# Wider bias columns, filler matmuls in the last batch, two stores on the scalar queue and one sum placed earlier, in a two-stage attention kernel

**Profile.** The page is one execution under the profiler, slowest core; times in us unless marked ns, Lnnn a source line. Parts: engine busy times, 40 slices in busy tenths (PEclk is TensorE's granted clock), DMA queues, the critical chain, the costliest instruction groups (busy, mean ns, idle before and its releaser), DMA issues.

```text
span 227.7 us, 8101 instructions
## 1 busy us (share of the span) xinstructions
PE 213.6 (94%) x3192; PEld 187.0 (82%) x3192; DVE 163.9 (72%) x471; ACT 132.2 (58%) x321; POOL 59.2 (26%) x88
## 2 busy tenths in 40 slices
PE   7899999989999999999999999999999999984981
PEld 7547989878998899889989898899889989873960
DVE  5699565756975797579758885789568856896480
ACT  2465733268646865496739672877378746735240
POOL 7500150010641064105420443034311443002000
PEclk9999758999999999999999999999999999996796
DMA  6962420232002430242024212422220221020004
GB/s 181 368 131 73 91 42 0 92 104 44 0 27 102 99 48 17 112 103 36 15 106 111 36 23 92 118 35 31 92 92 8 38 92 46 6 36 12 3 0 92
DMA packets 41759, 15.69 MB, mean 69 GB/s; under 512 B 35344, under 2 KB 37392, under 8 KB 41744
## 3 DMA queue, kind: packets, MB, share of 16 engines
q1 hardware_dynamic: 40352, 13.58, 23.1%
q10 hardware_dynamic: 1392, 1.90, 2.3%
HBM read 5.51 MB, written 2.10 MB: 33 GB/s over the span
## 4 chain that ended last, share of the span: by engine, by line
PE 83%; DVE 7%; ACT 3%; issue 3%; POOL 1%; POOLq 0%; DVEq 0%; ACTq 0%
PE bank L1046 52%; PE bank L1114 7%; PE bank L1136 7%; PE bank L1290 4%; PE bank L1145 3%; DVE moments L661 1%; PE bank L1189 1%; PE bank L1070 1%; ACT kv L445 1%; PE bank L1214 1%; PE bank L1458 1%; PE bank L1432 1%; PE bank L1228 1%; ACT xn L427 1%; DVE kv L721 1%
## 5 line engine op out<-in xcount | busy, mean ns | idle before, releaser
L445 ACT ACTIVATE kv<-bank,head_scale 128x256 f32<-128x256 f32 x64 | 25.1, 475 | 13.8 <-PE bank L1114 13.7
L434 ACT ACTIVATE k_v<-bank 128x512 f32<-128x512 f32 x32 | 19.1, 596 | 20.1 <-PE bank L1046 17.9
L334 POOL TENSOR_TENSOR xt_lo<-xn,xn_hi 128x256 fp32r<-128x256 f32 x14 | 13.1, 960 | 59.3 <-DVE xn_hi L713 59.3
L721 DVE TENSOR_TENSOR kv<-bank,block_mask 128x512 f32<-128x512 f32 x32 | 20.5, 683 | 0.9 <-PE bank L1114 0.9
L1136 PE MATMUL bank<-kv,q 64*32 64x128 f32 x1024 | 19.3, 283 | 1.1 <-ACT q L438 1.1
L348 POOL TENSOR_TENSOR rstd<-var_eps,minus_half 128x4 f32<-128x4 f32 x8 | 8.2, 1021 | 39.6 <-DVE var_eps L702 39.6
L1114 PE MATMUL bank<-v_wide,k_v 64*32 64x128 f32 x1024 | 18.4, 273 | 0.0
L460 ACT ACTIVATE o_hi<-bank 128x256 fp32r<-128x256 f32 x30 | 12.8, 507 | 9.5 <-PE bank L1145 9.3
L1136 PEld LDWEIGHTS bank<-kv,q 64*32 64x32 f32 x1024 | 14.9, 108 | 3.3 <-issue 1.6
L1046 PE MATMUL bank<-o_hi,wout_hi 128*128 128x256 f32 x60 | 16.9, 282 | 0.0
L1046 PE MATMUL bank<-o_lo,wout_hi 128*128 128x256 f32 x60 | 16.8, 279 | 0.0
(11 more groups left out here) (244 smaller groups left out, 676.6 us busy)
## 6 DMA issues: line engine op xcount, KB each, us to landing
v_wide<-k_v SPq DMA_DIRECT2D x61, 64.0 KB, 1.9
x_blk<-in_x_dram SPq DMA_DIRECT2D x56, 32.0 KB, 2.0
x_kept<-x_chan SPq DMA_DIRECT2D x7, 256.0 KB, 2.3
x_res<-x_kept SPq DMA_DIRECT2D x7, 256.0 KB, 2.3
out_dram<-y_blk SPq DMA_DIRECT2D x56, 32.0 KB, 1.5
wqkv_in<-in_L_conv_w_qkv_dram SPq DMA_DIRECT2D x2, 384.0 KB, 6.7
wqkv_in<-in_L_conv_w_qkv_dram ACTq DMA_DIRECT2D x2, 384.0 KB, 7.7
wl<-in_L_conv_Wk_dram ACTq DMA_DIRECT2D x1, 256.0 KB, 3.4
```

Source lines behind the costliest of these rows:

```text
L334: pool.tensor_tensor(turn_to(xt_lo[:, c, :]), turn_from(xn[0][:, c, :]), turn_from(xn_hi[0][:, c, :].bitcast(FP32)), ALU.subtract)
L434: act.activation(k_v[:, axis, :, t, :], src[:, :].rearrange("p (i d) -> p i d", i=2), ACT.Copy).then_inc(kv_taken, 1)
L445: last = act.activation(kv[axis][:, 1, :, :, :, head // 2, own].rearrange("p t c s e -> p (t c s) e"), kv_bank[1][:, :].rearrange("p (a e) ...
L721: last = dve.tensor_tensor(kv[axis][:, 0, :, :, :, pair, :].rearrange("p t c s e -> p (t c s) e"), kv_bank[0][:, :].rearrange("p (a e) -> ...
```

**Starting point.**

- time, median of 3 runs: 229.9 us (228.83 to 230.45)
- the profiled execution: 230.14 us, of which its span 227.7 us
- busy: PE, DVE, ACT, POOL: 213.6 (94%), 163.9 (72%), 132.2 (58%), 59.2 us (26%)
- mean granted PE clock over the span: 0.955 of full speed
- chain that ended last: PE 83%, DVE 7%, ACT 3%, issue 3%, POOL 1%

**Reference program.**

```
x = x + L0(gn(x))   # 16 heads, linear attention (no softmax) along columns and along rows
x = x + L1(gn(x))   # softmax attention along rows and along columns, with a distance penalty
gn: 32 groups of 8 channels per image, mean and variance over tokens and the group's channels

L1: q = x Wq^T + bq; k = x Wk^T + bk; v = x Wv^T + bv
    r_attn = softmax(q.k along a row    - gw * (i-j)^2);  c_attn = the same along a column
    out = (r_attn v + c_attn v) Wo^T + bo
```

**Change tried.** Five edits.

1. The bias vector of each fold matmul is broadcast to 56 columns (`SPREAD`), so that each of these 14 matmuls writes 56 equal columns instead of one. `take_columns` reads every 56th column.
2. `keep_busy(7)` ahead of the last `group_mean`, `keep_busy(4)` ahead of the last `group_variance`, `keep_busy(4)` ahead of the last `transpose_weights`, and `keep_busy(6)` behind it.
3. The wait for the folded value weights (`r_split`) moves from the end of the prologue's `project(0)` to the first `project_values` of each iteration; the wait for `fold_split` there goes.
4. The two stores of the last batch are issued by ACT, behind its last copies, instead of by SP behind batch 6's stores.
5. `final_sum(6)` on DVE stands between the two last softmax tiles instead of behind them.

```diff
+SPREAD = 56
+        def folded(i):
+            return fold_bank[:, i * SPREAD:(i + 1) * SPREAD]
...
             store_y(LAST - 1)
-            for t in range(TT):
-                sp.wait_ge(last_y_ready, t + 1)
-                sp.dma_start(out_dram[LAST, t * P:(t + 1) * P, :], y_last[:, t, :]).then_inc(stored, 16)
             sp.wait_ge(stored, 16 * (BLOCKS * LAST + TT))
...
                 act.activation(at_last[:, t, :], last_at_bank[t][:, 0:TOKENS], ACT.Copy).then_inc(last_at_taken, 1)
+            for t in range(TT):
+                act.wait_ge(last_y_ready, t + 1)
+                act.dma_start(out_dram[LAST, t * P:(t + 1) * P, :], y_last[:, t, :]).then_inc(stored, 16)
...
-                const(dve.tensor_copy(r_col[:, :], fold_bank[:, DIM:DIM + CC]))
+                const(dve.tensor_copy(r_col[:, :], fold_bank[:, 0:CC * SPREAD:SPREAD]))
...
             for t in range(TT):
+                if t == 1:
+                    final_sum(LAST - 1, bank[5])
                 dve.wait_ge(last_exp, t + 1)
...
-            final_sum(LAST - 1, bank[5])
             turn_y(LAST - 1)
...
             def project_values(b, t):
+                if t == 0:
+                    pe.wait_ge(r_split, 2)
...
-                        pe.matmul(fold_bank[:, DIM + 2 * i + m:DIM + 2 * i + m + 1], wl1[:, weight, e, m * P:(m + 1) * P],
-                                  bias_in[:, vector, e:e + 1], start=(e == 0), stop=(e == CC - 1))
+                        pe.matmul(folded(CC * i + m), wl1[:, weight, e, m * P:(m + 1) * P],
+                                  bias_in[:, vector, e:e + 1].broadcast_to([P, SPREAD]), start=(e == 0), stop=(e == CC - 1))
...
                 project_q(b + 1, 1)
-                if not has_prev:
-                    pe.wait_ge(fold_split, 2)
-                    pe.wait_ge(r_split, 2)
...
             pe.wait_ge(vp_lo_done, TT * LAST)
+            keep_busy(7)
             group_mean(LAST)
+            keep_busy(4)
             group_variance(LAST)
+            keep_busy(4)
             transpose_weights(LAST - 1, bank[4])
+            keep_busy(6)
```

More of the change, by code:

```diff
@@ L865, in take_columns @@
                 dve.wait_ge(fold_ready, 2)
-                const(dve.tensor_copy(r_col[:, :], fold_bank[:, DIM:DIM + CC]))
-                dve.tensor_copy(c1[:, :], fold_bank[:, DIM + CC:DIM + 2 * CC]).then_inc(bias_step, 1)
-                dve.tensor_copy(s0[:, :], fold_bank[:, DIM + 2 * CC:DIM + 2 * CC + 1]).then_inc(bias_step, 1)
-                dve.scalar_tensor_tensor(bias_col[:, :], fold_bank[:, DIM + 3 * CC:DIM + 4 * CC], 2.0, bias_in[:, 3, :], ALU.mult, ALU.add
+                const(dve.tensor_copy(r_col[:, :], fold_bank[:, 0:CC * SPREAD:SPREAD]))
+                dve.tensor_copy(c1[:, :], fold_bank[:, CC * SPREAD:2 * CC * SPREAD:SPREAD]).then_inc(bias_step, 1)
+                dve.tensor_copy(s0[:, :], fold_bank[:, 2 * CC * SPREAD:2 * CC * SPREAD + 1]).then_inc(bias_step, 1)
+                dve.scalar_tensor_tensor(bias_col[:, :], fold_bank[:, 3 * CC * SPREAD:4 * CC * SPREAD:SPREAD], 2.0, bias_in[:, 3, :], ALU.mult, ALU.add
                                          ).then_inc(bias_step, 1)
@@ L1213, in fold_columns @@
                     for e in range(CC):
-                        pe.matmul(fold_bank[:, DIM + 2 * i + m:DIM + 2 * i + m + 1], wl1[:, weight, e, m * P:(m + 1) * P],
-                                  bias_in[:, vector, e:e + 1], start=(e == 0), stop=(e == CC - 1))
+                        pe.matmul(folded(CC * i + m), wl1[:, weight, e, m * P:(m + 1) * P],
+                                  bias_in[:, vector, e:e + 1].broadcast_to([P, SPREAD]), start=(e == 0), stop=(e == CC - 1))
             def fold_scalar():
                 for e in range(CC):
-                    pe.matmul(fold_bank[:, DIM + 2 * CC:DIM + 2 * CC + 1], bq_rep[:, e, :], bias_in[:, 1, e:e + 1],
+                    pe.matmul(folded(2 * CC), bq_rep[:, e, :], bias_in[:, 1, e:e + 1].broadcast_to([P, SPREAD]),
                               start=(e == 0), stop=(e == CC - 1))
@@ L1227, in fold_row @@
                     for e in range(CC):
-                        last = pe.matmul(fold_bank[:, DIM + 3 * CC + m:DIM + 3 * CC + m + 1], wo_t[:, e, m * P:(m + 1) * P],
-                                         bias_in[:, 2, e:e + 1], start=(e == 0), stop=(e == CC - 1))
+                        last = pe.matmul(folded(3 * CC + m), wo_t[:, e, m * P:(m + 1) * P],
+                                         bias_in[:, 2, e:e + 1].broadcast_to([P, SPREAD]), start=(e == 0), stop=(e == CC - 1))
                 last.then_inc(fold_ready, 1)
```

**Effect.** Run time went down by 3.1%.

The changed kernel took 222.84 us, the median of 4 runs (222.01 to 225.01); the kernel before, measured beside it, took 230.18 (4 runs, 228.83 to 231.91). The ratio is 0.969, with a 95% interval of 0.960 to 0.979. The profiled execution took 223.22 us, its span 221.0. Over the faster runs only, no edit made alone is clearly faster than no edit, so these are judged by the stretches of their profiles.

What follows compares the result with a forecast made beforehand. PE was taken to bound the kernel, busy 94% of the span, with two stretches at reduced clock. The terms 4.2 + 0 - 0.1 + 1.9 + 1.1 = 7.1 us took 230.14 to 223.0, range 221.7 to 225.4.

Steps and rivals of the forecast that it cites:

- the fold: Prologue: 56-column instructions leave the clock at 2.4 GHz after 26 us, so `o_lo` begins 4.2 us earlier.
- the fillers: Epilogue: fillers keep the clock at 2.4 GHz from first `t` matmul to first score; 1.9 us won, 0.1 lost to overshoot.
- The moved wait: Loop's start: queries waited 1.13 us for ACT's copy of q, so moving the `r_split` wait gains 0.
- The end: After the last softmax: earlier `final_sum` gives 0.2 us, ACT issuing the last two stores 0.9; together 1.1.
- the first: Rival, prologue: the first slow stretch is shortened, not removed; 224.1 to 225.2 us, chance 0.20.
- third rival: Prologue: the first slow stretch stays whole, PE being already busy; 227.2 us, chance 0.15.
- second rival: End: landing of the eight small-row stores, not their issue, sets the end; the 0.9 falls away, 223.9 us, chance 0.07.
- fourth: Rival, epilogue: fillers run at 1.2 GHz, 5.1 us late; 234.1 us without the fold's gain, 229.9 with it, chance 0.03.

Runs made afterwards that it cites:

- the one profile with the long issue: The kernel before with only the last two stores issued by ACT and batch 6's sum between the softmax tiles; 228.64 us, median of 10 runs.

**Why the prediction came out right.**

The total was forecast at 223.0 us and came at 222.84. Its two large terms, the fold and the fillers, were right in mechanism and size, but two misses cancelled in the total, and that they did was luck.

**The fold: right, for an execution in which the clock falls.** Predicted 4.2 us, 4.09 measured. Its steps held: DVE bound the sequence, took the columns 10.59 us after the first mask (10.76 by the prediction) and began `o_lo` after 14.70 (14.56). An instruction of the fold cost 0.117 us rather than the 0.111 predicted. All seven profiles with 56 columns have 14.71 to 14.94. Of those with one column three have the whole sag (18.80, 18.81, 19.21), one a short one (16.07, with the edit of the wait alone) and one none (14.73). What the prediction missed is that the sag was no fixed property of the kernel before. It was worked out from one execution; over all runs, edit 1 alone was worth 2.7 us in the median, while in the changed kernel the return to one column cost 4.6. That difference is not settled: four of edit 1's ten runs took 228.3 to 230.5, and none of these was profiled. Their mean granted clocks are on record, 0.971 once and 0.979 three times, where the profiled run has 0.978 and the profiled before, with both sags, 0.955. So none of them holds both sags whole, and what made them longer is not shown; a late rise at the start, which this mean doesn't count, would be one candidate.

**The moved wait: this step failed.** "At the loop's start PE's queries waited 1.13 us for ACT's copy of q, not for the folded weights": the wait was for the folded weights. A releaser in the trace is the event that came last before the wait ended, and ACT's fourth copy ended at 50.75 beside queries that began at 50.74. What the queries need is the third copy. In ACT's timeline of the kernel before, the third and the fourth:

```profile
38.53 0.63 ACT L438 ACTIVATE q<-bank 128x512 f32<-128x512 f32 x1
...
50.14 0.61 ACT L438 ACTIVATE q<-bank 128x512 f32<-128x512 f32 x1
```

The third had ended at 39.16, eleven microseconds before the queries. The last part of the folded weights, `wvo_lo`, ended at 50.08, 0.66 ahead of them:

```profile
49.93 0.15 DVE L877 TENSOR_TENSOR wvo_lo<-r_col,wvo_hi 128x4 fp32r<-128x4 f32 x1
```

In the five profiles with the wait ahead of the loop the stretch from `o_lo` to the queries takes 11.80 to 11.92 us, in the eight without it 10.72 to 10.76. The step is worth 1.1 to 1.2 us instead of 0; putting `r_split` back alone returns 1.08 of the 1.19. Of the 1.02 us of PE's idle time with the wait put back, 0.47 lies ahead of the release and 0.55 behind it; what the latter is, no run tells.

**The fillers: right.** Predicted 1.9 less 0.1; measured 1.78 plus 0.06. The 4.12 us that the prediction started from was read off the chain; in PE's timeline the same stretch is 3.98, and what is left of it, 2.20, lies near the predicted 2.25 (no row shows the 0.15 allowed there for the first weight load; 2.20 leaves 0.11 beside the 18 units). Nothing overshot: the fillers of the profile end where the next matmul was due. The clock stayed up through 207 to 214.

**The end: 0.3 more than predicted.** 0.92 was predicted for the stores and 1.09 measured (0.32 in the one profile with the long issue). The sum between the softmax tiles gave 0.32, where 0.2 was predicted; the profile of the fillers alone, with no sag in this stretch either, has 6.71 us from score to turn, against 6.28, so up to 0.43.

**The misses that cancelled.** The terms add up to 8.4 us: 4.09 + 1.19 - 0.12 + 0.06 + 1.78 + 0.32 + 1.09. The prediction had 7.1; the 1.3 more are the moved wait and the end. The start took 1.59 back, in this execution: the prediction took it as fixed, since no edit touches it and the clock line reads full there, and 20.04 was the earliest mask of all thirteen profiles. From the profiled before the terms alone lead to 221.7, the lower end of the forecast's own range.

**The rivals.** A shortened or whole first sag (the first and third) was not seen with 56 columns, but both are real states of the narrower fold: short in one profile of one column, whole in three of one column and in that of 28. So the third rival's reason, that PE was busy already, was not the point; at the same recorded busy time (5.85 of 6 us) the clock fell with 28 columns and stayed with 56. The section "Why this matters for your kernels" of the Trainium skill's page "TensorE: Matmul & The Clock Gate" asks for no idle gaps between bursts, and means longer gaps than any single one here. The fillers of the epilogue go its way (before, PE was busy for 0.60 of the 3 us from 204 to 207, in pieces between waits of at most 1.55, and the clock fell at 207; with them it was idle for 0.09 of 7 and the clock stayed up); the prologue of the narrow fold does not, where PE was recorded busy for 5.85 of the 6 us ahead of the fall at 26.1. The second rival, the landing of the eight stores, falls: turn to end shrank by 1.09 with two fewer issues on SP, and by 0.75 more with three fewer. The fourth, fillers at half speed, did not occur; the clock was up when PE reached them.

**What to carry to other kernels.**

A releaser that the trace names is the last event before the wait ended. Before a moved wait is priced at nothing, look up which count of which semaphore the waiting instruction needs and when that count was reached. And where the clock falls in a stretch, look at more than one execution of the same program before the stretch is priced; a filler was free here, cut to the length of the wait in which it stands.

**What the runs showed of the hardware.**

- The clock is not the same from one execution of a program to the next: with the same program up to there it rose between 4.9 and 13.8 us from the start (and in one execution fell again from 8.26 to 11.67), and with one column it fell near 26 to 30 us in four of five profiles and not in the fifth. The first went with a start that varied by 2.9 us, the second with 4.1 us in the stretch behind it; each is more than most of the edits were worth.
- A PE that is recorded busy can lose its clock. With the fold's vectors one or 28 columns wide it fell near the fold in five of six profiles; with 56, in none of seven. In the pair with the same rise and the same recorded busy time it fell with 28 and stayed with 56.
- One issue of a store on SP took 1.25 us, when ACT's began issuing beside it, where its neighbours took 0.45; in six other profiles with the same overlap the eight took 3.83 to 3.85, and 3.77 to 4.00 where SP issued them alone.
- The 0.55 us between the release of a wait at the loop's entry and PE's first instruction behind it (0.66 in the trace of before) is gone where PE doesn't stop there: in the changed kernel the queries follow the products without a gap.
